# Inner chunks of a mixture-of-experts stage taken in twos

### Which function is being tuned?

```python
def _L1_ffn_ref(hidden_states, W_r, b_r, W1, b1, W2, b2, A1, B1, A2, B2):
    ...
    probs = jax.nn.softmax(x @ W_r.T + b_r, axis=-1)
    w_topk, idx_topk = jax.lax.top_k(probs, K)
    base1 = x @ W1.T + b1
    u1 = jnp.einsum('nd,erd->ner', x, A1)
    ...
    for k in range(K):
        oh = jax.nn.one_hot(idx_topk[:, k], E, dtype=x.dtype)
        z1 = (u1 * oh[:, :, None]).reshape(N, E * R)
        h = act(base1 + z1 @ B1_rf * SCALING)
        u2 = jnp.einsum('nf,erf->ner', h, A2)
        z2 = (u2 * oh[:, :, None]).reshape(N, E * R)
        y = h @ W2.T + b2 + z2 @ B2_rf * SCALING
        res = res + w_topk[:, k:k + 1] * y
    ...
    x = x + _L1_ffn_ref(_layernorm(x, axis=-1), L1_ffn_W_r, ...)
```

### Which lines change?

The banks for the inner chunks become four, and the buffers of activations six. The fourth bank comes from the two transpose banks: one is left, and the bank of the router's logits takes the other's part. The fourth base is made ahead of the router's transposes. The loop goes by two chunks: two bases, then four row-half products (rank1, rank0, rank1, rank0), then the four column-half products of the two chunks before. The early output products between the last chunks are gone; six chunks of the first output tile follow after the last column-half products. ScalarE makes the activations in the order in which TensorE finishes the sums, and the semaphore counts go by that order (`turn_of`).

```diff
--- before.py
+++ after.py
@@ -1822,8 +1822,7 @@
 
 
     with Phase(nc, "f1b") as ph:
-        HB = 3
-        EARLY = 4
+        HB, HH = 4, 6
         logits = ph.sb("logits", [P, TPB, E1])
         warm = ph.sb("warm", [P, LANES])
         top = ph.sb("top", [P, TPB, 8])
@@ -1841,13 +1840,14 @@
         zT = ph.sb("zT", [P, BLK])
         wideT = ph.sb("wideT", [P, BLK])
         wb = ph.sb("wb", [P, 2, BLK])
-        h = ph.sb("h", [P, HB, 2, BLK])
+        h = ph.sb("h", [P, HH, 2, BLK])
         h_w = ph.sb("h_w", [P, 2, 2, BLK])
         h_sum = ph.sb("h_sum", [P, FM, BLK])
         z2T = ph.sb("z2T", [P, BLK])
         hid = [ph.ps(f"hid{j}", [P, BLK]) for j in range(HB)]
-        first = ph.ps("first", [P, TPB, E1 + E1 * R1])
-        turned = [ph.ps(f"turned{j}", [P, BLK]) for j in range(2)]
+        first_bank = ph.ps("first", [P, BLK])
+        first = first_bank[:, 0:TPB * (E1 + E1 * R1)].rearrange("p (j n) -> p j n", j=TPB)
+        turned = ph.ps("turned", [P, BLK])
         u2 = ph.ps("u2", [P, BLK])
 
         y = [ph.ps("y", [P, 2, D]), u2[:].rearrange("p (a d) -> p a d", a=2)]
@@ -1869,8 +1869,14 @@
         xnT = G.xnT[:].rearrange("p k b t -> p k (b t)")
         x_flat = G.x[:].rearrange("p b i d -> p (b i) d")
         ER = E1 * R1
-        spare = [turned[0][:], turned[1][:], u2[:], y[0][:].rearrange("p a d -> p (a d)")]
+        spare = [turned[:], first_bank[:], u2[:], y[0][:].rearrange("p a d -> p (a d)")]
         laid_out = [spare[0], spare[1], spare[3], spare[0]]
+        hid_order = [(0, 0), (1, 0)]
+        for m in range(FM):
+            hid_order.append((m, 1))
+            if m + 2 < FM:
+                hid_order.append((m + 2, 0))
+        turn_of = lambda m, k: hid_order.index((m, k)) + 1
         with Stage(nc, G) as block:
             @block.sync
             def _(sp):
@@ -1883,10 +1889,10 @@
                 def body(it, nxt):
                     pool.wait_ge(turn_out, now(it, 4, 4, credit=True))
                     for m in range(FM):
-                        pool.wait_ge(h_done, now(it, 2 * FM, 2 * m + 2, credit=True))
+                        pool.wait_ge(h_done, now(it, 2 * FM, turn_of(m, 1), credit=True))
                         if m >= 2:
                             pool.wait_ge(sum_done, now(it, FM, m - 1, credit=True))
-                        nc.gpsimd.tensor_tensor(h_w[:, m % 2, 1], h[:, m % HB, 1], wb[:, 1], ALU.mult).then_inc(hw_pool, 1)
+                        nc.gpsimd.tensor_tensor(h_w[:, m % 2, 1], h[:, m % HH, 1], wb[:, 1], ALU.mult).then_inc(hw_pool, 1)
                     if nxt is None:
                         block.leave(pool, "gpsimd")
                     for c in range(2):
@@ -1910,7 +1916,7 @@
                     def base(m):
 
                         if m >= HB:
-                            pe.wait_ge(h_done, now(it, 2 * FM, 2 * (m - HB) + 2, credit=True))
+                            pe.wait_ge(h_done, now(it, 2 * FM, turn_of(m - HB, 1), credit=True))
                         elif it:
                             pe.wait_ge(h_done, before(it, 2 * FM, 2 * FM))
                         for k in range(KC):
@@ -1924,17 +1930,17 @@
 
                     def rank1(m):
 
-                        pe.wait_ge(h_done, now(it, 2 * FM, 2 * m + 1, credit=True))
+                        pe.wait_ge(h_done, now(it, 2 * FM, turn_of(m, 0), credit=True))
                         nc.tensor.matmul(hid[m % HB][:], W["B1"][ER:2 * ER, m * P:(m + 1) * P], zT[ER:2 * ER], start=False,
                                          stop=True, skip_group_check=True).then_inc(hid_done, 1)
 
                     def adapter2(m):
 
-                        pe.wait_ge(h_done, now(it, 2 * FM, 2 * m + 2, credit=True))
+                        pe.wait_ge(h_done, now(it, 2 * FM, turn_of(m, 1), credit=True))
                         if m == 0 and it:
                             pe.wait_ge(x_added, before(it, 2, 2))
                         for k in range(2):
-                            ins = nc.tensor.matmul(u2[k * ER:(k + 1) * ER], W["A2"][:, m], h[:, m % HB, k],
+                            ins = nc.tensor.matmul(u2[k * ER:(k + 1) * ER], W["A2"][:, m], h[:, m % HH, k],
                                                    start=(m == 0), stop=(m == FM - 1))
                         ins.then_inc(u2_done, 1)
 
@@ -1944,6 +1950,7 @@
                         for s in range(2, NBLOCKS):
                             norm.turn(pe, s, spare[s])
                     base(2)
+                    base(3)
                     if it == 0:
                         norm.wait(pe, NBLOCKS - 1)
                     if it:
@@ -1976,18 +1983,20 @@
                         pe.wait_ge(z2_ready, now(it, 1, 1))
                         return nc.tensor.matmul(y[c][:, j], z2T[:, cols], W["B2"][:], start=False, stop=True)
 
-                    for m in range(FM):
+                    for m in range(0, FM, 2):
                         if m and m + 2 < FM:
                             base(m + 2)
-                        if m == FM - 1:
-                            output(0, 0, range(EARLY))
-                        rank1(m)
-                        if m + 2 < FM:
-                            rank0(m + 2)
-                        if m >= 1:
+                            base(m + 3)
+                        for n in (m, m + 1):
+                            rank1(n)
+                            if n + 2 < FM:
+                                rank0(n + 2)
+                        if m:
+                            adapter2(m - 2)
                             adapter2(m - 1)
-                    output(0, 0, range(EARLY, FM - 2))
+                    adapter2(FM - 2)
                     adapter2(FM - 1)
+                    output(0, 0, range(FM - 2))
                     if nxt is not None:
                         router(nxt)
                     for c in range(2):
@@ -2030,23 +2039,17 @@
 
                     def hidden(m, k):
 
-                        act.wait_ge(hid_done, now(it, 2 * FM, hid_order.index((m, k)) + 1))
-
-                        if m >= HB:
-                            act.wait_ge(u2_done, now(it, FM, m - HB + 1, credit=True))
-                            act.wait_ge(hw_pool, now(it, FM, m - HB + 1, credit=True))
-                            act.wait_ge(hw_dve, now(it, FM, m - HB + 1))
-                        nc.scalar.activation(h[:, m % HB, k], hid[m % HB][:], ACT.Gelu_apprx_tanh, bias=W["b1"][:, m:m + 1])\
+                        act.wait_ge(hid_done, now(it, 2 * FM, turn_of(m, k)))
+
+                        if m >= HH:
+                            act.wait_ge(u2_done, now(it, FM, m - HH + 1, credit=True))
+                            act.wait_ge(hw_pool, now(it, FM, m - HH + 1, credit=True))
+                            act.wait_ge(hw_dve, now(it, FM, m - HH + 1))
+                        nc.scalar.activation(h[:, m % HH, k], hid[m % HB][:], ACT.Gelu_apprx_tanh, bias=W["b1"][:, m:m + 1])\
                             .then_inc(h_done, 1)
 
-                    hid_order = [(0, 0), (1, 0)]
-                    for m in range(FM):
-                        hid_order.append((m, 1))
-                        if m + 2 < FM:
-                            hid_order.append((m + 2, 0))
-                    for m in range(FM):
-                        hidden(m, 0)
-                        hidden(m, 1)
+                    for m, k in hid_order:
+                        hidden(m, k)
                     if nxt is not None:
                         exponential(nxt)
 
@@ -2099,8 +2102,8 @@
                 def body(it, nxt):
                     dve.wait_ge(turn_out, now(it, 4, 4, credit=True))
                     for m in range(FM):
-                        dve.wait_ge(h_done, now(it, 2 * FM, 2 * m + 1, credit=True))
-                        nc.vector.tensor_tensor(h_w[:, m % 2, 0], h[:, m % HB, 0], wb[:, 0], ALU.mult).then_inc(hw_dve, 1)
+                        dve.wait_ge(h_done, now(it, 2 * FM, turn_of(m, 0), credit=True))
+                        nc.vector.tensor_tensor(h_w[:, m % 2, 0], h[:, m % HH, 0], wb[:, 0], ALU.mult).then_inc(hw_dve, 1)
                         dve.wait_ge(hw_dve, now(it, FM, m + 1))
                         dve.wait_ge(hw_pool, now(it, FM, m + 1, credit=True))
                         if m == 0:
```

### What does the profiler show before the change?

The page is one execution under the profiler, slowest core; times in us unless marked ns, Lnnn a source line. Parts: engine busy times, 40 slices in busy tenths (PEclk is TensorE's granted clock), DMA queues, the critical chain, the costliest instruction groups (busy, mean ns, idle before and its releaser), DMA issues.

```text
span 937.7 us, 12201 instructions; the slowest of 8 cores (931.8 to 937.7 us)
## 1 busy us (share of the span) xinstructions
PE 876.3 (93%) x4164; PEld 563.7 (60%) x4164; DVE 587.9 (63%) x1329; ACT 361.1 (39%) x755; POOL 265.8 (28%) x354
## 2 busy tenths in 40 slices
PE   5899999999999899979999899997999998999996
PEld 4577777686787454545565555454354376665655
DVE  6663763663616577796869698972352356736685
ACT  1543443433422546564544344531432224332151
POOL 2210320311215255553434334431221320102141
PEclk9999999999999999999999999999999999999999
DMA  8800000000003100044555755654700000000000
GB/s 274 273 1 1 1 2 0 1 1 0 1 1 80 57 0 1 0 102 102 131 148 129 166 131 127 143 122 124 226 1 1 0 1 1 1 1 1 1 1 11
DMA packets 32733, 55.40 MB, mean 59 GB/s; under 512 B 8088, under 2 KB 20640, under 8 KB 32544
## 3 DMA queue, kind: packets, MB, share of 16 engines
q1 hardware_dynamic: 32384, 53.85, 21.9%
q10 hardware_dynamic: 288, 0.79, 0.3%
HBM read 26.04 MB, written 0.26 MB: 28 GB/s over the span
## 4 chain that ended last, share of the span: by engine, by line
PE 68%; DVE 16%; issue 5%; DMA 2%; ACT 2%; PEld 2%; PEldq 2%; SPq 1%; ACTq 0%; POOL 0%; POOLq 0%; DVEq 0%
PE l1a_score L1310 10%; PE l1q_pv L1624 5%; PE l0a_proj L428 5%; PE l0a_y L537 5%; PE l0a_pv L498 4%; PE f2b_hid L2735 3%; PE f1b_hid L1917 3%; PE l0a_score L480 3%; PE l1q_pv L1638 2%; PE f1b_hid L1928 2%; DVE l0a_rope_b L659 2%; DVE l0a_rope_b L660 2%; PE f2b_out L2765 2%; DVE l1a_score L1318 2%; DVE l0a_rope_a L658 2%
## 5 line engine op out<-in xcount | busy, mean ns | idle before, releaser
L1318 DVE CUSTOM_DVE_ANT_0 l1a_score<-l1a_score,l1w_future 128x256 f32<-128x256 f32 (+6 forms) x112 | 91.2, 827 | 30.7 <-PE l1a_score L1310 30.0
L391 POOL TENSOR_SCALAR_AFFINE_SELECT l0a_probs<-l0a_probs 64x256 f32<-64x256 f32 x112 | 48.3, 431 | 175.4 <-ACT l0a_probs L604 160.3
L206 POOL TENSOR_TENSOR g_rstd<-g_veps,g_minus_half 128x2 f32<-128x2 f32 x29 | 20.5, 709 | 199.1 <-DVE g_veps L200 198.4
L1310 PE MATMUL l1a_score<-l1w_kB,l1q_q 128*128 128x512 f32 (+3 forms) x176 | 71.1, 516 | 4.2 <-ACT g_slot L1327 3.1
L1310 PE MATMUL l1a_score<-l1w_kA,l1q_q 128*128 128x512 f32 (+3 forms) x176 | 70.8, 514 | 2.4 <-ACT l1a_probs L1327 2.1
L1327 ACT ACTIVATE l1a_probs<-l1a_score,l1q_neg_max 128x256 f32<-128x256 f32 (+6 forms) x64 | 48.0, 754 | 47.0 <-DVE l1q_neg_max L1318 42.1
L498 PEld LDWEIGHTS l0a_pv<-l0a_v,l0a_probs 128*128 128x128 f32 x480 | 57.0, 192 | 13.6 <-issue 12.1
L498 PE MATMUL l0a_pv<-l0a_v,l0a_probs 128*128 128x129 f32 x480 | 60.6, 279 | 4.5 <-DVE l0a_enc L691 4.5
L1327 ACT ACTIVATE g_slot<-l1a_score,l1q_neg_max 128x384 f32<-128x384 f32 (+5 forms) x48 | 40.6, 847 | 61.2 <-DVE l1q_neg_max L1318 51.9
L428 PE MATMUL l0a_proj<-g_xnT,l0w_q 128*128 128x256 f32 x256 | 59.3, 384 | 2.6 <-DVE l0a_rope_b L660 2.6
L537 PE MATMUL l0a_y<-l0w_o,l0a_encT 128*128 128x256 f32 x256 | 56.6, 379 | 0.0
(11 more groups left out here) (411 smaller groups left out, 1800.1 us busy)
## 6 DMA issues: line engine op xcount, KB each, us to landing
l1w_rot<-l1a_probs SPq DMA_DIRECT2D x42, 128.0 KB, 2.4
l1w_q<-g_slot SPq DMA_DIRECT2D x36, 128.0 KB, 2.4
l1w_q<-g_slot SPq DMA_DIRECT2D x36, 96.0 KB, 2.2
l1w_rot<-l1a_probs SPq DMA_DIRECT2D x36, 96.0 KB, 2.2
l1w_q<-g_slot SPq DMA_DIRECT2D x24, 112.0 KB, 2.3
l1w_rot<-l1a_probs SPq DMA_DIRECT2D x24, 112.0 KB, 2.3
f2w_w<-in_f_w SPq DMA_DIRECT2D x2, 1280.0 KB
l0w_o<-in_L_attn_out_kernel SPq DMA_DIRECT2D x1, 2048.0 KB, 23.1
```

Source lines behind the costliest of these rows:

```text
L391: nc.gpsimd.affine_select(out=part[at, :, at], in_=part[at, :, at], compare_op=ALU.is_ge, fill=0.0, base=0, pattern=[[0, GROUP], [sign, P ...
L1310: ins = self.nc.tensor.matmul(out[:, lo:hi], self.Q.q[:, h // 2, h % 2, i * P:(i + 1) * P], keys[:, 0, lo:hi], start=True, stop=True)
L1318: self.nc.vector.tensor_tensor_reduce(self.scores_of(n), self.scores_of(n), self.W.future[:, SEQ - (n // NH + 1) * P:SEQ], -1.0, FAR, ALU. ...
```

### How long did it take before?

| | before |
|---|---|
| median of 3 runs | 938.55 us (936.73 to 1018.8) |
| profiled execution: own time, span of the slowest core | 939.46 us, 937.7 us |
| spans of the eight cores | 931.8 to 937.7 us |
| TensorE busy | 876.3 us, 93% |
| VectorE / ScalarE / GpSimd busy | 587.9 / 361.1 / 265.8 us |
| share of TensorE in the chain that ended last | 68% |

### What happened to the run time?

The kernel needs nearly the same time, 0.49% less.

The kernel became a little faster: the ratio to the kernel before is 0.9951, 95% interval 0.9938 to 0.9965 (17 runs of each), which is 4.6 us of 939.2. The prediction had 931.4 us, 7.2 us less.

The account below looks back on a forecast made before the run. TensorE was taken to bound the first MoE stage. Each block falls from 32.24 to 28.66 us, 3.58 less, twice 7.2 us, so 938.55 - 7.2 = 931.4 us, between 928.0 and 936.0.

Parts of the forecast that it names:

- each change between base, row-half and column-half products: First MoE stage, TensorE: each change of the kind of product costs 0.15 to 0.20 us, about 0.54 us a cycle.
- chunks in twos: First MoE stage's loop: taking two chunks per cycle pays the changes of kind half as often.
- the wait before the fourth base: First cycle's 0.77 us wait for ScalarE goes, as four row-half products (1.92 us instead of 1.06) cover the activation.
- a later stage that swallows part of the gain: Weaker miss, behind the first MoE stage: part of the gain is lost there; no size or separate chance given.
- The steps of the sum: Per block, first row-half products to next block's router: 26.94 us plus 1.72 for the fourth base, 28.66 against 32.24.
- The case feared: Row halves in fours stop overlapping: three groups cost 1.72 us more each, kernel near 941.8 us; no separate chance given.
- No new wait of TensorE: Router's VectorE chain gets 1.72 us more before its transposes; output sums hide behind column-half groups, so no new wait.
- The step that was too large: Whole kernel: the stage's full gain, 3.58 us a block, twice 7.2 us, comes off 938.55.

### Why was the prediction right in the stage, and where part of the gain went?

The prediction said that the stage is bound by TensorE, that each change between base, row-half and column-half products costs 0.15 to 0.20 us, that chunks in twos pay this half as often, and that the wait before the fourth base goes; sum 7.2 us. It named a later stage that swallows part of the gain as a weaker miss, with neither a cause nor a price. The stage gave 7.6 us on every core, and behind it some cores lost over 2 us again, so that the kernel gave 4.6 (ratio 0.9951, interval 0.9938 to 0.9965).

**The main cause of the gain is fewer changes of kind and two waits less.** With the same products and six more changes in each block, the stage went from 103.6 to 105.7 us: twelve changes, 0.175 us each, no wait between them. From the first row-half products to the next block's router, the timeline before has 23 changes of kind and after it has 9. At this price fourteen changes are 2.5 us; the two waits for ScalarE, 0.77 and 0.34 us, make it 3.6, and 3.7 were measured (32.24 us less 28.56). With the four banks, the fourth base made ahead, the six buffers and ScalarE's new order, but chunk by chunk, the stage took 107.9 us: 3.3 us come from these, 2.2 of them the two waits in both blocks, and 4.3 from taking chunks in twos, where twelve changes less in each block (21 to 9) would be 4.2. The Trainium skill, page TensorEngine Tiling (Array Packing), section Key Properties, says that a change of the tiling mode drains TensorE, and gives no price. The 0.175 us agree with it.

**The steps of the sum held.** Two chunks' base, row-half and column-half products were put at 3.63 + 1.92 + 1.87 us and took 3.63 + 1.92 + 1.86; a block's inner stretch at 28.66 and took 28.56. The case feared, that row halves in a run of four no longer overlap and the kernel ends near 941.8 us, did not come: they ran side by side in fours as they had in twos. No new wait of TensorE arose in the stage. One wait the sum did not name, the 0.34 us before a row-half product late in each block, went as well.

**The step that was too large is the last one: that all of the stage's gain reaches the end.** It took the time behind the stage as fixed. That time was 172.9 to 176.2 us before and 172.9 to 178.1 after, with the same instructions. It was not fixed before either: on four of the eight cores the granted clock already stood at half in two later places (at the first, four passes of 512 columns took 3.46 us on one core where they took 1.79 on another), and these cores had 175.6 to 176.2 us where the other four had 172.9 to 173.2. In the next attention stage TensorE waits 1.91 us for VectorE; on six of eight cores of the changed kernel's profiled execution, and on four of eight of another, the granted clock stood at half, 1.2 GHz, behind that wait, so that the same eight products took 1.93 instead of 1.06 us and the two parts of that stage 50.2 instead of 48.0 us. Before the change no core of the profiled execution showed it.

**The runs tie the new drop to when the stage ends, and to the idle time, not to the new order.** Two runs speak for the first, each by one profiled execution: the changed kernel with 0.87 us of empty products ahead of the stage's end dropped on none of eight cores, and the kernel before with 2.6 us of them dropped on three of eight, with 177.6 to 178.1 us behind the stage. One run shows the second: with 14 empty transposes in the wait of 1.91 us no core dropped, and the slowest of four cores averaged 929.6 us where the kernel before had 937.4. Counted over the runs by how much the stage was shorter than before: none of eight cores each at 0, 3.3 and 6.7 us, ten of sixteen at 7.6 (with the wait left as it is), four of eight at 5.5, three of eight at 2.6 us longer. The count does not grow with the shift; why these shifts and not the others was not worked out. The Trainium skill, page TensorE: Matmul & The Clock Gate, section What's actually happening, says that the clock gate is set by a monitor of TensorE's recent activity whose window runs free and does not start anew with the kernel. A drop that comes on some cores and not on others at the same instruction agrees with it.

**Why the slowest core gets less than the average.** The time is that of the slowest core. With both kernels on one chip the mean of the cores fell from 935.1 to 928.0 us, the slowest of four from 938.5 to 932.4. The longest time behind the stage rose by 1.9 us (176.2 to 178.1), which takes 7.6 to 5.7. The ratio's interval is 3.3 to 5.8 us, so 5.7 lies within it.

**What stays open.** Whether anything is missing between 5.7 and 4.6 us can't be told: cores reach the stage up to 9 us apart (646 to 655 us on the undisturbed cores of the changed kernel), ahead of the change. That the drop is what costs time behind the stage is shown on the cores that have it; as a gain of the whole kernel when it is taken away, it is within the intervals (0.9921, 0.9877 to 0.9964, against 0.9951), and there the two later drops were nearly all gone as well (one of them, on one core), for a reason that was not tested.

### What carries over to other kernels?

Where products of different array shapes alternate, count the changes of shape and take the price from the trace, as the time from one group's start to the next less its passes; grouping equal shapes gained that price for each change here, with a bank more, so that no new wait arose. Do not take what lies behind a shortened stage as fixed: compare its length core by core, and look at the granted clock where TensorE sits idle for a microsecond or two. Here such an idle stretch could be filled with empty products at no cost, since they ended before the awaited operand was there (0.37 us of the wait were left).

### What did the runs show of the hardware that was not expected?

- Behind one and the same wait of 1.91 us the granted clock fell from 2.4 to 1.2 GHz on some cores and not on others, in one execution. On core 7 of the changed kernel it was at half from 786.9 to 792.9 us, with TensorE busy for 5.05 of these 6 us; the two parts of that attention stage took 2.2 us longer.
- With 14 empty transposes (1.69 us) in that wait the clock stayed at 2.4 GHz through that attention stage on all eight cores of one execution.
- The clock also fell where TensorE had waited less: in the kernel before it went to half on four of eight cores at the first large products of the next expert stage, behind 16 passes of eight columns and, on core 3, no wait over 0.51 us in the 8 us before; four passes of 512 columns took 3.46 us there, 1.79 on a core without this drop.
- With 2.6 us of added work the slowest core of the old kernel's profiled execution took 947.5 us, 9.8 more than in the profiled execution without it; 5.2 of that lie ahead of the added work (that core reached the stage at 656.0 us, the slowest one before at 650.8), and 2.0 behind it (177.8 against 175.7).
